# A graph-network kernel on one Trainium2 chip: batch norm applied to pairs of graphs, and seven products in split form

### What is the reference?

```python
h = jnp.maximum(_layernorm(x, axis=-1), 0.0)
agg = jnp.einsum('nm,bmd->bnd', A_hat, h)
x1 = agg.reshape(-1, d)
h = jax.nn.relu(_batchnorm(x1 @ W1.T + b1, g1, be1))   # 256 features
out = h @ W2.T + b2                                    # 128 features
out = _batchnorm(out, g2, be2)                         # mean and variance over all 16 graphs
x = x + out
```

### What was edited?

The first two graphs stay as they are. From graph 2 on, one ACT instruction applies a half of the batch norm to the two graphs of a pair (128x1024). The ring now frees by pairs: ACT writes pair q once PE is done with all of pair q-2. Graphs 7, 8, 9, 11, 12, 13 and 15 are multiplied in parts, with three buffers for upper parts. The casts of `Y1` are one instruction for a graph, behind both halves. Those of graphs 9 and 13 are on ACT, the others on DVE; the rests of graphs 9 and 15 are on DVE, the others on POOL. ACT also casts the four tiles of P, two after pair 1 and two after pair 2.

```diff
-            for b in range(2, B):
-                if b >= 4:
-                    act.wait_ge(s_w2, b - 3)
+            for q in range(1, PAIRS):
+                if q >= 2:
+                    act.wait_ge(s_w2, 2 * q - 2)
                 for h in range(C1):
-                    bn1_applied(b, h)
+                    nc.scalar.activation(Y1_PAIR[q % 2][:, h], H1[:, h, 2 * q:2 * q + 2], ACT.Relu,
+                                         bias=bn_shift[:, h:h + 1], scale=bn_scale[:, h:h + 1]).then_inc(s_y, 1)
+                for t in P_HI_AFTER.get(q, ()):
+                    act.wait_ge(s_P, 2 + 5 * NT)
+                    nc.scalar.activation(Pn[0][:, t], Pn_raw[:, t], ACT.Copy).then_inc(s_Pnhi, 1)
+                for b in HI_ON_ACT:
+                    if b // 2 == q:
+                        k = SPLIT_Y.index(b)
+                        if k >= 3:
+                            act.wait_ge(s_w2, SPLIT_Y[k - 3] + 1)
+                        act.wait_ge(s_y, y_count(b, C1 - 1))
+                        nc.scalar.activation(Y1_HI[k % 3][:], Y1[b % 4], ACT.Copy).then_inc(s_whi, 1)
...
-        SPLIT_BESIDE = {0: ((P_PART, 0),), 1: ((P_PART, 1),), 2: ((P_PART, 2),), 3: ((P_PART, 3),),
-                        6: ((Y_PART, 9),), 8: ((Y_PART, 11),), 10: ((Y_PART, 13),), 12: ((Y_PART, 15),)}
+        SPLIT_Y = (7, 8, 9, 11, 12, 13, 15)
+        HI_ON_ACT = (9, 13)
+        LO_ON_DVE = (9, 15)
+        HI_BESIDE = {5: (7,), 6: (8,), 8: (11,), 10: (12,), 12: (15,)}
+        LO_BESIDE = {7: (9,), 13: (15,)}
+        P_HI_AFTER = {1: (0, 1), 2: (2, 3)}
...
             def y_hi(b):
+                k = SPLIT_Y.index(b)
+                if k >= 3:
+                    dve.wait_ge(s_w2, SPLIT_Y[k - 3] + 1)
+                dve.wait_ge(s_y, y_count(b, C1 - 1))
+                nc.vector.tensor_copy(Y1_HI[k % 3][:], Y1[b % 4]).then_inc(s_y1hi, 1)
+
+            def y_lo(b):
+                if b in HI_ON_ACT:
+                    dve.wait_ge(s_whi, 3 + HI_ON_ACT.index(b) + 1)
+                else:
+                    dve.wait_ge(s_y1hi, SPLIT_Y.index(b) - sum(c in HI_ON_ACT for c in SPLIT_Y[:SPLIT_Y.index(b)]) + 1)
                 for h in range(C1):
-                    dve.wait_ge(s_y, y_count(b, h))
-                    nc.vector.tensor_copy(Y1_HI[SPLIT_Y.index(b) % 2][:, h], Y1[b % 4][:, h]).then_inc(s_y1hi, 1)
+                    nc.vector.tensor_tensor(Y1_LO[b % 4][:, h], Y1[b % 4][:, h], as_f32(Y1_HI[SPLIT_Y.index(b) % 3][:, h]),
+                                            ALU.subtract).then_inc(s_Phi, 1)
...
             for k, b in enumerate(SPLIT_Y):
+                if b in LO_ON_DVE:
+                    continue
+                if b in HI_ON_ACT:
+                    pool.wait_ge(s_whi, 3 + HI_ON_ACT.index(b) + 1)
+                else:
+                    pool.wait_ge(s_y1hi, k - sum(c in HI_ON_ACT for c in SPLIT_Y[:k]) + 1)
                 for h in range(C1):
-                    pool.wait_ge(s_y1hi, C1 * k + h + 1)
-                    nc.gpsimd.tensor_tensor(Y1_LO[b % 4][:, h], Y1[b % 4][:, h], as_f32(Y1_HI[k % 2][:, h]), ALU.subtract).then_inc(s_y1lo, 1)
+                    nc.gpsimd.tensor_tensor(Y1_LO[b % 4][:, h], Y1[b % 4][:, h], as_f32(Y1_HI[k % 3][:, h]), ALU.subtract).then_inc(s_y1lo, 1)
```

More of the change, by code:

```diff
@@ L170, in graph_stack_kernel @@
         Y1_RING = Region(Y1_at, MATRIX)
[L171 to L174, removed]
+        Y1_PAIR, Y1, Y1_LO = [], [], []
+        for k in range(2):
+            Y1_PAIR.append(Y1_RING.take(f"Y1_{k}", [P, C1, 2, N]))
+            pair_lo = nc.alloc_sbuf_tensor_at(f"Y1_lo_{k}", [P, C1, 2, N], f32r, offset=Y1_RING.last)
+            Y1 += [Y1_PAIR[k][:, :, i] for i in range(2)]
+            Y1_LO += [pair_lo[:, :, i] for i in range(2)]
         AG_at = L0.at
         AG = [L0.take2(f"AG{s}", [P, N]) for s in range(2)]
-        Y1_HI = [nc.alloc_sbuf_tensor_at(f"Y1_hi_{k}", [P, C1, N], f32r, offset=AG_at + 4 * C1 * N * k) for k in range(2)]
+        Y1_HI = [nc.alloc_sbuf_tensor_at(f"Y1_hi_{k}", [P, C1, N], f32r, offset=where)
+                 for k, where in enumerate((AG_at, AG_at + 4 * C1 * N, XN_at))]
         w1n, W1T = L0.take_raw2("W1T", [P, C1 * P])
@@ L283, in graph_stack_kernel @@
         s_Ahlo = sem("AhT_lo_ready")
-        s_whi = sem("weights_hi_ready")
+        s_whi = sem("weights_hi_then_later_bn1_hi_ready")
         s_wlo = sem("weights_lo_ready")
@@ L303, in graph_stack_kernel @@
         s_ATlo = sem("layer1_matrix_lo_ready")
-        s_Phi = sem("diffusion_matrix_transposed_hi_ready")
+        s_Phi = sem("P_transposed_hi_then_later_bn1_lo_ready")
         s_Pnhi = sem("diffusion_matrix_hi_ready")
@@ L821, in y_count @@
         def y_count(b, h):
-            return b + C1 * h + 1 if b < 2 else C1 * b + h + 1
+            return b + C1 * h + 1 if b < 2 else 4 + C1 * (b // 2 - 1) + h + 1
         POW_BANK = (FIRST_POWER_BANK, 6, 7, 6)
@@ L946, in graph_stack_kernel @@
         Y_PART, P_PART = "y", "p"
-        SPLIT_BESIDE = {0: ((P_PART, 0),), 1: ((P_PART, 1),), 2: ((P_PART, 2),), 3: ((P_PART, 3),),
-                        6: ((Y_PART, 9),), 8: ((Y_PART, 11),), 10: ((Y_PART, 13),), 12: ((Y_PART, 15),)}
-        SPLIT_Y = [which for b in sorted(SPLIT_BESIDE) for what, which in SPLIT_BESIDE[b] if what == Y_PART]
+        SPLIT_Y = (7, 8, 9, 11, 12, 13, 15)
[4 more added lines that the diff above has]
+        P_HI_AFTER = {1: (0, 1), 2: (2, 3)}
         @block.tensor
@@ L959, in _ @@
                         pe.wait_ge(s_wlo, 3)
-                        pe.wait_ge(s_y1lo, C1 * k + h + 1)
-                        last = products(w2_bank(b)[:], tuple(part[:, h] for part in W2_parts), (Y1_HI[k % 2][:, h], Y1_LO[b % 4][:, h]),
+                        if b in LO_ON_DVE:
+                            pe.wait_ge(s_Phi, NT + C1 * LO_ON_DVE.index(b) + h + 1)
+                        else:
+                            pe.wait_ge(s_y1lo, C1 * (k - sum(c in LO_ON_DVE for c in SPLIT_Y[:k])) + h + 1)
+                        last = products(w2_bank(b)[:], tuple(part[:, h] for part in W2_parts), (Y1_HI[k % 3][:, h], Y1_LO[b % 4][:, h]),
                                         h == 0, h == C1 - 1)
@@ L1108, in _ @@
             nc.vector.tensor_scalar(wTd[:], wT[:], d_col[:], DT, ALU.mult, ALU.mult).then_inc(s_wts, 1)
-            def P_hi(t):
-                dve.wait_ge(s_P, 2 + 5 * NT)
-                nc.vector.tensor_copy(Pn[0][:, t], Pn_raw[:, t]).then_inc(s_Pnhi, 1)
             def y_hi(b):
+                k = SPLIT_Y.index(b)
[8 more added lines that the diff above has]
+                    dve.wait_ge(s_y1hi, SPLIT_Y.index(b) - sum(c in HI_ON_ACT for c in SPLIT_Y[:SPLIT_Y.index(b)]) + 1)
                 for h in range(C1):
-                    dve.wait_ge(s_y, y_count(b, h))
-                    nc.vector.tensor_copy(Y1_HI[SPLIT_Y.index(b) % 2][:, h], Y1[b % 4][:, h]).then_inc(s_y1hi, 1)
+                    nc.vector.tensor_tensor(Y1_LO[b % 4][:, h], Y1[b % 4][:, h], as_f32(Y1_HI[SPLIT_Y.index(b) % 3][:, h]),
+                                            ALU.subtract).then_inc(s_Phi, 1)
             def p2_sum(t):
@@ L1131, in _ @@
             for b in range(B):
-                for what, which in SPLIT_BESIDE.get(b, ()):
-                    (P_hi if what == P_PART else y_hi)(which)
+                for which in HI_BESIDE.get(b, ()):
+                    y_hi(which)
+                for which in LO_BESIDE.get(b, ()):
+                    y_lo(which)
                 if 1 <= b < 1 + NT:
```

### What did one profiled run look like?

The page is one execution under the profiler, slowest core; times in us unless marked ns, Lnnn a source line. Parts: engine busy times, 40 slices in busy tenths (PEclk is TensorE's granted clock), DMA queues, the critical chain, the costliest instruction groups (busy, mean ns, idle before and its releaser), DMA issues.

```text
span 289.0 us, 3963 instructions; the slowest of 8 cores (285.8 to 289.0 us)
## 1 busy us (share of the span) xinstructions
PE 277.1 (96%) x1362; PEld 224.7 (78%) x1362; DVE 199.0 (69%) x529; ACT 169.1 (58%) x335; POOL 126.6 (44%) x154
## 2 busy tenths in 40 slices
PE   7599999999999999999999999989999999999996
PEld 6588888888875446788878677778889898888896
DVE  1588898999588998684657566676799766523412
ACT  2476887799847999167248565756844125423330
POOL 1438799889741878717989100050008201000000
PEclk9999999999999999999999999999999999999999
DMA  6999000000150000000040000004000000000002
GB/s 102 316 335 329 24 0 3 0 1 0 41 215 1 0 0 0 3 0 2 0 145 0 0 2 0 0 3 128 0 2 0 0 2 0 0 2 0 0 0 75
DMA packets 4195, 12.53 MB, mean 43 GB/s; under 512 B 592, under 2 KB 2000, under 8 KB 3280
## 3 DMA queue, kind: packets, MB, share of 16 engines
q1 hardware_dynamic: 4032, 12.26, 13.3%
q10 hardware_dynamic: 144, 0.02, 0.1%
HBM read 11.76 MB, written 0.52 MB: 42 GB/s over the span
## 4 chain that ended last, share of the span: by engine, by line
PE 80%; DVE 9%; ACT 6%; issue 3%; DMA 1%; POOL 0%; DVEq 0%; ACTq 0%; POOLq 0%
PE bank L56 19%; PE bank L58 19%; PE bank L57 19%; PE bank L965 7%; PE bank L1370 3%; PE bank L1972 2%; PE bank L497 2%; DMA H<-adj_dram 1%; ACT bank L1413 1%; ACT lstm_gate_g L1413 1%; ACT lstm_tanh L1423 1%; DVE WqT_lo L1801 1%; PE bank L1328 1%; DVE bank L1473 1%; DVE lstm_h L1483 1%
## 5 line engine op out<-in xcount | busy, mean ns | idle before, releaser
L595 ACT ACTIVATE XN<-x_rest,shift,rstd 128x128 f32<-128x128 f32 x56 | 23.1, 487 | 4.4 <-DVE shift L680 4.4
L56 PE MATMUL bank<-AhT_hi,HN_hi 128*128 128x512 f32 x64 | 25.2, 394 | 0.3 <-DVE AhT_lo L714 0.3
L58 PE MATMUL bank<-AhT_hi,HN_lo 128*128 128x512 f32 x64 | 24.9, 390 | 0.0
L57 PE MATMUL bank<-AhT_lo,HN_hi 128*128 128x512 f32 x64 | 24.9, 389 | 0.0
L1029 ACT ACTIVATE Y<-H,bn_shift,bn_scale 128x512 f32<-128x512 f32 x32 | 23.1, 801 | 1.3 <-DVE bn_shift L1086 0.9
L965 PE MATMUL bank<-Y,W2T 128*128 128x512 f32 x48 | 21.5, 594 | 0.1
L626 ACT ACTIVATE H<-bank,vec 128x512 f32<-128x512 f32 x32 | 20.9, 682 | 0.8 <-PE bank L58 0.3
L400 POOL TENSOR_TENSOR HN_lo<-XN,HN_hi 128x512 fp32r<-128x512 f32 (+1 forms) x14 | 17.8, 1270 | 7.1 <-DVE HN_hi L734 7.1
L1413 ACT ACTIVATE bank<-bank,lstm_bias 128x256 f32<-128x256 f32 (+2 forms) x28 | 15.0, 537 | 9.1 <-PE bank L1370 7.7
L727 DVE BATCH_NORM_STATS2 st<-H 128x6 f32<-128x512 f32 x30 | 18.8, 678 | 0.2
L965 PEld LDWEIGHTS bank<-Y,W2T 128*128 128x128 f32 x48 | 9.0, 190 | 10.8 <-issue 7.4
(11 more groups left out here) (351 smaller groups left out, 854.2 us busy)
## 6 DMA issues: line engine op xcount, KB each, us to landing
x_rest<-x_dram SPq DMA_DIRECT2D x3, 1024.0 KB, 12.9
H<-adj_dram SPq DMA_DIRECT2D x4, 256.0 KB, 8.5
AT_raw<-adjT_dram SPq DMA_DIRECT2D x1, 1024.0 KB, 17.4
P_raw<-adj_dram SPq DMA_DIRECT2D x1, 1024.0 KB, 20.0
WihT<-L_WihT_dram SPq DMA_DIRECT2D x1, 1024.0 KB, 5.4
WqT_raw<-adjT_dram SPq DMA_DIRECT2D x1, 1024.0 KB, 4.8
WhhT<-L_WhhT_dram SPq DMA_DIRECT2D x1, 768.0 KB, 6.8
X<-x_dram SPq DMA_DIRECT2D x2, 256.0 KB, 7.3
```

Of the source, the lines that this page charges most:

```text
L56: nc.tensor.matmul(out, w[0], m[0], start=first, stop=False)
L57: nc.tensor.matmul(out, w[0], m[1], start=False, stop=False)
L58: return nc.tensor.matmul(out, w[1], m[0], start=False, stop=last)
L595: last = nc.scalar.activation(XN[s][:, t], xin(2 * q + s)[:, t], ACT.Relu, bias=shift[:, s, t:t + 1], scale=rstd[:, s, t:t + 1])
```

### What were the times without the change?

| | before |
|---|---|
| time, median of 3 runs | 290.48 us (290.45 to 291.98) |
| the profiled execution's own time | 291.35 us |
| its span on the slowest core (core 7) | 289.0 us |
| spans of the 8 cores | 285.8 to 289.0 us |
| PE / DVE / ACT / POOL busy | 96% / 69% / 58% / 44% of the span |
| PE's share of the chain that ended last | 80% |
| first matmul with `W2T` starts | 92.66 us |
| first matmul after the sixteenth graph starts | 119.18 us |
| granted TensorE clock from 88 to 140 us | 1.00 |
| from 102 to 107 us, busy in 5.00 us: PE / DVE / ACT / POOL | 5.00 / 4.86 / 5.00 / 3.78 us |

### Faster or slower?

Run time went up by 2.8%.

The changed kernel takes 298.82 us (median of 4 runs, 298.74 to 300.01) against 290.81 us before: ratio 1.0278, 95% interval 1.0237 to 1.0318, 8.0 us slower. The forecast was 295.2 us with a range of 293.0 to 297.2 us.

The account below looks back on a forecast made before the run. PE was taken to bound the stage before; waits of 1.9 us at graph 8 and 3.1 us at pair 12/13 summed to 5.0 us later, less a little for overlaps, giving 295.2 us, range 293.0 to 297.2 us.

Parts of the forecast that it names:

- ACT's saving: On ACT, writing a pair of graphs in one instruction was estimated at 2.3 us instead of 2.9, off the path.
- three graphs changed from f32 to parts: On PE, a split graph costs 1.39 us against 1.72 plain, so three more remove 1.0 us of PE time.
- the latency through cast and POOL's rests: Before a split graph: both pair halves, a whole cast of about 0.8 us, then POOL's two rests at 1.28 us each.
- the wait at graphs 7 and 8: In the W2T stage, graph 8 would end near 110.4 us where before it ended near 108.5: 1.9 us lost.
- its terms: Graph 8's end: pair ready near 103.7, cast 0.8, four POOL rests 5.1, signalling 0.3, last three matmuls 0.7 us.
- the pair 12/13: Written only once graph 9 leaves PE: 9.3 us to graph 13's end against 6.2 before, so 3.1 us later.
- The sum of both waits: Over the stage, 1.9 plus 3.1 gives 5.0 us later, less a little for overlaps taken too strictly.
- The step that failed: On PE, matmuls of parts were taken to follow every 0.23 us throughout, with no term for a lowered clock.

### Why was the prediction right or wrong?

**The main cause, with its numbers.** Behind the batch norm a graph in parts needs a cast and a rest for each half before PE may begin that half. The changed kernel has seven such graphs, and twice POOL computes the rests of two neighbours in a row (7 and 8, 12 and 13). There PE waits for POOL; the stage of the second product grew from 26.5 to 32.8 us on cores whose clock stayed up, and to 36.5 us on the slowest, because PE came out of its pauses at half the clock. With POOL's rests replaced by shorter copies and no other edit (DVE's instructions beside them became shorter as well), the stage fell to 28.4 us and the time to 292.99 us (ratio to before 1.0077), with the clock up. With the pauses filled by 25 useless matmuls it took 296.89 us, 1.9 us less than the changed kernel.

The 8 us by the ratios to the kernel before, each as a share of 290.8 us: pairs and moved casts with the old four split graphs 1.0071, so 2.1 us; graph 7 in parts as well 1.0108, so 1.1 us more; graphs 8 and 12 too, pauses filled, 1.0199, so 2.6 us more; the lowered clock up to 1.0278, so 2.3 us (1.9 by the medians). Each ratio is known to about 0.7 us, the last to 1.2. The shares hold in this order of steps only: the changed kernel on a core of full clock has no pause at graphs 11, 14 and 15, where the kernel with the old four split graphs has its own.

**Right: direction and mechanism.** It was said that PE bounds the stage before, that ACT's saving is off the path, that three graphs changed from f32 to parts save only 1.0 us, and that the latency through cast and POOL's rests would make PE wait at graphs 7/8 and 12/13. The trace shows pauses at those graphs and at no others, all ended by POOL. ACT's pair took 2.36 us, estimated at 2.3. Graphs 14 and 15 kept their old pace, as said (3.1 us on core 0). The end moved with graph 15: behind the stage both kernels take 169.9 us.

**Too small: the wait at graphs 7 and 8.** Said: graph 8 ends 1.9 us later than before (its terms add up to 110.6 us and not the 110.4 that was written, so 2.1), and graph 9 keeps its pace. Measured on core 0: graph 9 ends 19.9 us after the first matmul of the stage instead of 17.2, so 2.7 us. The forecast had POOL's four rests of graphs 7 and 8 in one row, 5.1 us. Graph 8 is in the next pair, its cast took 1.25 us and not 0.8, and POOL stood idle for 0.63 us before it. Then POOL's rests of graph 8 took 1.48 us each and not 1.28, while DVE computed the rests of graph 9 beside them. With the idle time between them, the four took 6.1 us; against this, graph 7's pair was ready 0.4 us earlier than said. The Trainium skill, GPSIMD Engine Reference, section Specifications, says that POOL shares its SBUF interfaces with VectorE and contends with DVE instructions that have two inputs in SBUF. The trace agrees: such a rest of DVE took 0.65 us beside an idle POOL and 1.5 us beside a busy one.

**Too small: the pair 12/13.** Said: 9.3 us from the end of graph 9 to the end of graph 13, 3.1 more than before. Measured on core 0: 9.8 us (110.95 to 120.75), 3.6 more. POOL's four rests in a row took 5.44 us and not 5.1, the last of them beside DVE's cast of graph 15, which took 1.66 us. The sum of both waits was said to be 5.0 us and was 6.3 on a core of full clock.

**The step that failed: the clock is missing from the sum.** The forecast took every matmul of parts at 0.23 us, also behind the pauses that it foresaw, and gave no reason. On five of eight cores the granted clock fell in the stage from 1.00 to 0.50 and the parts came every 0.43 us; on the slowest core PE had been busy 1.99 of the 4 us ahead of the first fall, and that core lost 3.8 us of its stage. With the pauses filled by useless matmuls no core's clock fell. The Trainium skill, TensorE: Matmul & The Clock Gate, section Part 1, says that the throttled state is the default and activity lifts it; the filled kernel agrees, in which useless work kept the clock up. This term, 1.9 to 2.3 us of the kernel's time, put the result outside the range: without it the kernel takes 296.89 us, just inside. That is still 1.7 us above the forecast, 1.3 us of it from the two waits that were sized too small.

**Too narrow in the cause.** The forecast had a loss only at the split neighbours. But with pairs and moved casts and only the old four split graphs, the kernel already took 293.12 us, 2.1 us more than before by the ratio. In its trace the stage is 1.7 us longer (28.2 us), and what follows it 0.6 us (170.5 instead of 169.9 us), as the last statistics come late. In part it is the ring by pairs: graph 15's halves come out of a 2.38 us pair that may begin only once graph 11 is done, and a whole-graph cast follows. Before, the first half was cast as soon as it was written. It is not shown how these 2.1 us divide between ring, whole casts and moved rests. Going back to single graphs on ACT with seven splits won 0.7 us from graph 9 to graph 13 and lost 1.4 us ahead of it, as ACT then was late, so the stage became longer (33.5 us). No run put the casts of P back on DVE.

### What carries over to other kernels?

Before work is taken off the bounding engine by preparing its operands elsewhere, add up the chain from the moment a buffer may be written to the moment the operand is ready, and set it beside the work that the bounding engine has left in that time: here a gain of 0.33 us for each graph was paid for with a chain of 4.9 us from the freed buffer to its first half (graph 12), and longer instructions (two graphs at once, both halves at once) made throughput better and this chain longer. Then price the pauses twice, once as time and once as TensorE's clock afterwards. Look at the cores one by one, since here the clock fell on five of eight and the slowest counts. Filling pauses with matmuls that nobody reads tells in one run how much of a loss is clock.

### What did the runs show of the hardware?

- In the changed kernel the granted clock fell although no single pause of PE was longer than 1.6 us. Ahead of the first fall on core 1 the longest pause was 0.97 us, and PE was busy 1.99 of 4 us. Core 0 was busy 2.00 of 4 us in the same place and kept its clock: with the same instructions on all eight cores, it fell on five and stayed up on three.
- A lowered clock can be free. With single graphs on ACT, cores with and without a fall had the same stage of 33.5 us.
- The same two-input DVE instruction, 128x512 from SBUF, took 0.65 us beside an idle POOL and 1.5 us beside POOL's rests, which slowed from 1.28 to 1.48 us in turn; a DVE cast of 128x1024 took 0.69 us beside an idle POOL and 1.25 us where it overlapped POOL's rest.
